# Two of twelve score blocks are masked by VectorE instead of by a penalty matmul

**Profile.** The page is one execution under the profiler, slowest core; times in us unless marked ns, Lnnn a source line. Parts: engine busy times, 40 slices in busy tenths (PEclk is TensorE's granted clock), DMA queues, the critical chain, the costliest instruction groups (busy, mean ns, idle before and its releaser), DMA issues.

```text
span 811.7 us, 18593 instructions
## 1 busy us (share of the span) xinstructions
PE 775.6 (96%) x4461; PEld 609.0 (75%) x4525; DVE 648.2 (80%) x3415; ACT 673.9 (83%) x1173; POOL 380.9 (47%) x450
## 2 busy tenths in 40 slices
PE   7999999899789999999999999889999999999997
PEld 4545566565566888888888888667888888888886
DVE  3888878632958999999999999119999999999982
ACT  3776645445989999999999999589999999999995
POOL 0002143342435565656565666125565656565552
PEclk9999999999799999999999999999999999999999
DMA  6000002000000000000000000000000000000000
GB/s 180 1 0 1 1 0 58 1 0 0 17 1 8 11 11 11 10 19 10 10 10 16 13 10 12 14 0 8 11 13 16 13 10 10 13 16 10 6 12 11
DMA packets 23482, 11.60 MB, mean 14 GB/s; under 512 B 2428, under 2 KB 23312, under 8 KB 23440
## 3 DMA queue, kind: packets, MB, share of 16 engines
q1 hardware_dynamic: 23440, 11.11, 4.9%
HBM read 4.81 MB, written 2.10 MB: 9 GB/s over the span
## 4 chain that ended last, share of the span: by engine, by line
PE 82%; DVE 10%; ACT 4%; issue 3%; POOL 1%; DMA 0%; DVEq 0%; POOLq 0%; ACTq 0%
PE ps L557 27%; PE ps L554 13%; PE ps L852 12%; PE ps L858 8%; PE ps L894 7%; PE ps L781 3%; PE ps L820 2%; PE ps L822 2%; PE ps L821 2%; DVE arena L1319 1%; PE ps L697 1%; PE ps L774 1%; PE ps L775 1%; PE ps L773 1%; ACT arena L1167 1%
## 5 line engine op out<-in xcount | busy, mean ns | idle before, releaser
L557 PE MATMUL ps<-ident,arena 128*128 128x128 f32 x1901 | 289.8, 274 | 5.1 <-DMA arena<-in_x 4.7
L1174 ACT ACTIVATE arena<-ps,arena 128x512 f32<-128x512 f32 x384 | 277.3, 722 | 1.3 <-PE ps L858 1.3
L1167 ACT ACTIVATE arena<-ps,arena 128x512 bf16<-128x512 f32 x384 | 274.7, 716 | 2.2 <-PE ps L852 1.4
L557 PEld LDWEIGHTS ps<-ident,arena 128*128 128x128 f32 x1901 | 238.4, 141 | 44.6 <-issue 7.6
L852 PE MATMUL ps<-sel,att_lo 128*128 128x512 f32 x384 | 191.7, 500 | 1.6 <-ACT arena L1174 1.2
L488 POOL TENSOR_TENSOR arena<-arena 128x512 f32<-128x512 f32 x128 | 131.7, 1051 | 104.5 <-DVE arena L1533 100.1
L1601 DVE SCALAR_TENSOR_TENSOR arena<-ps,arena 128x512 f32<-128x512 f32 x128 | 95.8, 749 | 49.0 <-PE ps L554 47.2
L497 POOL TENSOR_TENSOR arena<-arena 128x512 f32<-128x512 f32 x64 | 81.8, 1279 | 104.2 <-DVE arena L1601 104.2
L858 PE MATMUL ps<-arena,neg_ident 128*128 128x512 bf16 x320 | 122.4, 383 | 1.6 <-ACT arena L1167 1.6
L852 PEld LDWEIGHTS ps<-sel,att_lo 128*128 128x128 f32 x384 | 73.1, 191 | 19.7 <-ACT arena L1174 14.4
L894 PEld LDWEIGHTS ps<-up,arena 128*128 128x128 f32 x512 | 76.1, 191 | 8.3 <-DVE arena L1608 2.0
(11 more groups left out here) (202 smaller groups left out, 1341.9 us busy)
## 6 DMA issues: line engine op xcount, KB each, us to landing
arena<-in_x SPq DMA_DIRECT2D x4, 512.0 KB, 5.7
arena<-xnT SPq DMA_DIRECT2D x32, 64.0 KB, 1.9
arena<-x2T SPq DMA_DIRECT2D x32, 64.0 KB, 1.8
out<-arena SPq DMA_DIRECT2D x32, 64.0 KB, 1.5
w<-in_W SPq DMA_DIRECT2D x2, 256.0 KB, 5.8
up<-in_table_up SPq DMA_DIRECT2D x1, 512.0 KB, 6.5
arena<-in_table_down SPq DMA_DIRECT2D x1, 512.0 KB, 3.6
arena<-in_ffn_wq SPq DMA_DIRECT2D x1, 512.0 KB, 5.2
```

The source lines that it names most:

```text
L557: return mm(dst, src, idn, is_transpose=True, start=start, stop=stop, skip_group_check=True)
L1167: f(pen[n % 2], ps[:, n % RING, :], ACT.Relu, bias=cutb[q][:, h:h + 1], scale=-BIG).then_inc(S["a_pen"], 1)
L1174: f(mexp[n % 2], ps[:, n % RING, :], ACT.Exp, bias=nbias[q][:, h:h + 1]).then_inc(S["a_exp"], 1)
```

**Starting point.**

- median of 3 runs: 812.77 us (811.33 to 817.42)
- profiled execution: 813.57 us, span 811.7 us
- TensorE matmul busy: 775.6 us, 96% of the span
- ScalarE busy: 673.9 us, 83%
- VectorE busy: 648.2 us, 80%
- GpSimd busy: 380.9 us, 47%
- chain that ended last: PE 82%, DVE 10%, ACT 4%, issue 3%

**Task.**

```python
sim = jnp.einsum('pbnhd,hkpd->pbnhk', q, keys)
sx, ix = jax.lax.top_k(sim[0], TOPK)
sy, iy = jax.lax.top_k(sim[1], TOPK)
all_scores = (sx[..., :, None] + sy[..., None, :]).reshape(B, N, HEADS, TOPK * TOPK)
scores, pk = jax.lax.top_k(all_scores, TOPK)
...
h = jax.nn.gelu(h, approximate=False) * jax.nn.softmax(scores, axis=-1)
out = jnp.einsum('bnhk,bnhkd->bnd', h, wu)
```

**Change tried.** Blocks 5 and 9 of the twelve (E_BLOCKS) get no penalty: ScalarE takes their exponential right from the scores (e_weight), and VectorE multiplies it in place by the mask "score at least tau" (e_cut). The bank and the turn of such a block wait for e_cut. The two copies of turned parts (parts_out) go from VectorE to ScalarE, which does them where it took the exponentials of blocks 5 and 9. Counters of the other ten blocks are renumbered, and 20 more empty semaphore steps stand ahead of VectorE's code (LOOP_ALIGN).

```diff
+E_BLOCKS = (5, 9)
+C_BLOCKS = tuple(n for n in range(2 * NA) if n not in E_BLOCKS)
+NE, NC = len(E_BLOCKS), len(C_BLOCKS)
...
-LOOP_ALIGN = 35
+LOOP_ALIGN = 55
...
+        eexp = wk(HALF)
...
+            def free_after(t, n):
+                t, n = (t - 1, n + 2 * NA) if n < 0 else (t, n)
+                if n in E_BLOCKS:
+                    need(pe, S["e_cut"], t * NE + E_BLOCKS.index(n) + 1)
+                else:
+                    need(pe, S["a_exp"], t * NC + C_BLOCKS.index(n) + 1)
...
             def a_fill(t, q, n):
...
-                need(pe, S["a_exp"], t * (2 * NA) + n - RING + 1)
+                free_after(t, n - RING)
                 mm(ps[:, n % RING, :], splitT[q][:, h, :], sel[:, hf * HALF:(hf + 1) * HALF],
-                   start=True, stop=False, skip_group_check=True).then_inc(S["a_fill"], 1)
+                   start=True, stop=n in E_BLOCKS, skip_group_check=True).then_inc(S["a_fill"], 1)
...
             def tile(t, q, first):
                 for n in range(2 * NA):
-                    a_penalty(t, q, n)
+                    if n not in E_BLOCKS:
+                        a_penalty(t, q, n)
...
+            def e_weight(t, q, n):
+                h, k = A_HEADS[n % NA], E_BLOCKS.index(n)
+                act.wait_ge(S["a_fill"], t * (2 * NA) + n + 1)
+                turned_after(t, E_BLOCKS[k - 1] - (0 if k else 2 * NA))
+                f(eexp, ps[:, n % RING, :], ACT.Exp, bias=nbias[q][:, h:h + 1]).then_inc(S["e_exp"], 1)
+
+            def parts_out(t, q, part):
+                act.wait_ge(S["sp_turned"], 2 * t + part + 1)
...
+                f(splitT[q][:, 4 * part:4 * part + 4, :].rearrange("p h t -> p (h t)"), ps[:, 3, :],
+                  ACT.Identity).then_inc(S["sp_evac"], 1)
...
-                    a_cut(t, q, n)
-                    if n:
+                    if n in E_BLOCKS:
+                        e_weight(t, q, n)
+                    else:
+                        a_cut(t, q, n)
+                    if n - 1 in E_BLOCKS:
+                        if comes(t + 1):
+                            parts_out(t + 1, 1 - q, E_BLOCKS.index(n - 1))
+                    elif n:
                         a_weight(t, q, n - 1)
...
+            def e_cut(t, q, k):
+                n = E_BLOCKS[k]
+                h = A_HEADS[n % NA]
+                dve.wait_ge(S["e_exp"], t * NE + k + 1)
+                v.scalar_tensor_tensor(out=eexp, in0=ps[:, n % RING, :], scalar=tau[q][:, h:h + 1], in1=eexp,
+                                       op0=ALU.is_ge, op1=ALU.mult).then_inc(S["e_cut"], 1)
...
                     pairs8(nxt, r)
-                    parts_out(nxt, r, 0)
+                e_cut(t, q, 0)
+                if more:
                     pairs_drop8(nxt, r)
...
                     weight_sum(nxt, r)
-                    parts_out(nxt, r, 1)
+                e_cut(t, q, 1)
```

More of the change, by code:

```diff
@@ L296, in program @@
             "xn_in0", "xn_in1", "x2_in0", "x2_in1", "sim_mm", "sim_evac", "split_ok", "sp_turned", "sp_evac", "tau_ok", "gap_ok", "gap_exp",
-            "sum_ok", "ln_ok", "bias_ok", "uv_sub", "uv_exp", "a_fill", "a_pen", "a_acc", "a_exp", "a_turned",
+            "sum_ok", "ln_ok", "bias_ok", "uv_sub", "uv_exp", "a_fill", "a_pen", "a_acc", "a_exp", "e_exp", "e_cut", "a_turned",
             "d_fill", "d_wgt", "d_cut", "d_sum", "d_turned", "ct_used", "out_mm", "var_ok", "rstd_step", "rstd_ok",
@@ L850, in a_fill @@
                     pe.wait_ge(S["sp_evac"], 2 * t + 1)
-                need(pe, S["a_exp"], t * (2 * NA) + n - RING + 1)
+                free_after(t, n - RING)
                 mm(ps[:, n % RING, :], splitT[q][:, h, :], sel[:, hf * HALF:(hf + 1) * HALF],
-                   start=True, stop=False, skip_group_check=True).then_inc(S["a_fill"], 1)
+                   start=True, stop=n in E_BLOCKS, skip_group_check=True).then_inc(S["a_fill"], 1)
             def a_penalty(t, q, n):
-                pe.wait_ge(S["a_pen"], t * (2 * NA) + n + 1)
-                mm(ps[:, n % RING, :], neg_ident[:, :], pen[n % 2],
+                pe.wait_ge(S["a_pen"], t * NC + C_BLOCKS.index(n) + 1)
+                mm(ps[:, n % RING, :], neg_ident[:, :], pen[C_BLOCKS.index(n) % 2],
                    start=False, stop=True, skip_group_check=True).then_inc(S["a_acc"], 1)
@@ L871, in a_turn @@
                     need(pe, S["ct_used"], 2 * t + hf - 1)
-                pe.wait_ge(S["a_exp"], t * (2 * NA) + n + 1)
-                sum_up(mexp[n % 2], hf, n % NA == 0, False).then_inc(S["a_turned"], 1)
+                if n in E_BLOCKS:
+                    pe.wait_ge(S["e_cut"], t * NE + E_BLOCKS.index(n) + 1)
+                    src = eexp
+                else:
+                    pe.wait_ge(S["a_exp"], t * NC + C_BLOCKS.index(n) + 1)
+                    src = mexp[C_BLOCKS.index(n) % 2]
+                sum_up(src, hf, n % NA == 0, False).then_inc(S["a_turned"], 1)
             def d_fill(t, q, k):
@@ L1165, in a_cut, with turned_after @@
                 act.wait_ge(S["a_fill"], t * (2 * NA) + n + 1)
-                need(act, S["a_acc"], t * (2 * NA) + n - 1)
-                f(pen[n % 2], ps[:, n % RING, :], ACT.Relu, bias=cutb[q][:, h:h + 1],
+                need(act, S["a_acc"], t * NC + C_BLOCKS.index(n) - 1)
+                f(pen[C_BLOCKS.index(n) % 2], ps[:, n % RING, :], ACT.Relu, bias=cutb[q][:, h:h + 1],
                   scale=-BIG).then_inc(S["a_pen"], 1)
+            def turned_after(t, n):
+                t, n = (t - 1, n + 2 * NA) if n < 0 else (t, n)
+                need(act, S["a_turned"], t * (2 * NA) + n + 1)
+            def e_weight(t, q, n):
[5 more added lines that the diff above has]
+                act.wait_ge(S["sp_turned"], 2 * t + part + 1)
+                need(act, S["a_fill"], 2 * NA * (t - 1))
+                need(act, S["d_fill"], 2 * ND * (t - 1))
+                f(splitT[q][:, 4 * part:4 * part + 4, :].rearrange("p h t -> p (h t)"), ps[:, 3, :],
+                  ACT.Identity).then_inc(S["sp_evac"], 1)
             def a_weight(t, q, n):
[L1171 to L1174, removed]
+                h, k = A_HEADS[n % NA], C_BLOCKS.index(n)
+                act.wait_ge(S["a_acc"], t * NC + k + 1)
+                turned_after(t, C_BLOCKS[k - 2] - (0 if k >= 2 else 2 * NA))
+                f(mexp[k % 2], ps[:, n % RING, :], ACT.Exp, bias=nbias[q][:, h:h + 1]).then_inc(S["a_exp"], 1)
             def gap_exp(t):
```

**After the run.** The edit hardly moved the run time (-0.34%).

The kernel after takes 810.25 us (median, 808.34 to 813.78), measured beside 812.88 us for the kernel before: a ratio of 0.9966, with a 95% interval of 0.9951 to 0.9981. That is 2.6 us, where 12 us were forecast, and the time lies outside the range of 797 to 809 us. The profiled execution took 813.57 us (span 811.8 us), as long as that of before (span 811.7 us), and its loop began later: the first score matmul starts at 242.96 us, before at 240.47 us.

What follows compares the result with a forecast made beforehand. The prediction took TensorE to bound the 32-tile loop: 0.43 us less a tile gives 13.8 us, or 799 us; with some 2 us taken off for waits it predicted 801 us, range 797 to 809 us.

Steps and rivals of the forecast that it cites:

- TensorE's saving: Loop tile: penalty matmuls of blocks 5 and 9 stand in the chain with 0.21 and 0.22 us; removal saves 0.43 us.
- 15.89 us for the tile: Loop after the change: TensorE's work for one tile, down by 0.43 us from 16.32 us.
- the comparison of busy times: Loop tile: VectorE at 15.36 us and ScalarE both stay under TensorE's 15.89 us, ScalarE by only 0.2 us.
- the way to a slower kernel: VectorE's wait for ScalarE twice a tile: at 0.7 us each, tile 16.76 us, kernel about 827 us; slower by over 1%: 0.08.
- mask for copy is nearly an even exchange: VectorE, each tile: two copies of 686 ns go, two masked multiplies of 749 ns come, adding 0.13 us.
- off some 2 us: Short slots near a tile's end: TensorE now and then waits for ScalarE or VectorE; some 2 us taken off the gain.
- 13.8 us: Whole loop: full gain of 32 tiles times 0.43 us, which would give 799 us.
- TensorE's own pace: Loop before the change: TensorE sets the pace, its matmuls without gaps in the chain, one tile 16.32 us.

**Why the prediction was wrong.**

- **The main cause.** The exchange (VectorE's mask in place of the penalty matmul for two blocks of a tile, the two copies moved to ScalarE) took 0.43 us of TensorE's work out of every tile, and an ordinary tile, away from the ends of the loop's two halves, stayed at 16.42 us, because VectorE's run through the tile, handed on by ScalarE's waits, already ended as late as TensorE could use it. The run, from VectorE's masked product on the scores of slot 3 (TensorE has a slot for each of a tile's twelve blocks, 0 to 11) to the sum of the weights, takes 8.27 us before and 8.33 us after (means over the ordinary tiles); from the logarithm behind it to the score matmul of slot 11 it is 2.62 us before, 2.53 us after, and 2.62 us where the kernel before leaves out the two penalties and nothing else. The kernels with VectorE's work cut by some 0.8 us a tile (four of eight replacements in one of its searches left out) show what this costs: there the same exchange shortens the ordinary tile from 16.22 to 15.91 us and is worth 10.55 us (794.43 against 804.98 us, 1.3%), while with VectorE's full work it shortens the ordinary tile by nothing and was worth 2.6 us (810.25 against 812.88 us).
- **TensorE's saving.** The forecast took 0.21 and 0.22 us for the two penalties from the chain. That was right: from score matmul to score matmul, slots 5 and 9 went from 1.56 and 1.45 us to 1.35 and 1.23 us. Its 15.89 us for the tile that would result was reached, 15.91 us, but only with VectorE shortened, and from a kernel before that then took 16.22 us and not 16.32.
- **The step that failed** was the comparison of busy times: VectorE at 15.36 us a tile and ScalarE at some 15.68 us are both under TensorE's 15.89 us, therefore neither would hold TensorE by much. A sum of busy time leaves out the pauses that an engine can't fill. VectorE starts its run when TensorE's scores of slot 3 are there, goes through searches, cuts and masks to the sum of the weights, and only then can ScalarE take the logarithm; ScalarE has this in its fixed list ahead of the penalty for block 10, and TensorE waits for that penalty. Slots 5 and 9 lie inside that stretch, so what TensorE saved there it waited for in slots 10 and 11: they grew from 1.33 and 0.89 us to 1.56 and 1.06 us. ScalarE's idle time ahead of that logarithm was there before, 6.1 us in 12 tiles, and grew only to 7.3 us; what is new is that TensorE now comes early enough to wait for what lies behind it: its waits for penalties, of which the view lists none before, are 4.2 us in the same 12 tiles. The chain after leaves TensorE from slot 4 to slot 10 in every second tile.
- **The exchange itself cost nothing that matters.** Leaving the two penalties out of the kernel before, with the copies on VectorE as they were and no mask in place of the penalties, gave 812.76 us beside 814.59 us (0.9983, 0.9959 to 1.0008), and the same tile of 16.42 us. The new wait of VectorE for an exponential, which the forecast named as the way to a slower kernel, is there: 0.9 us over 6 waits in 12 tiles. It was priced at 0.7 us twice a tile and came to 0.075 us a tile. The chain does enter VectorE by this wait in every second tile, but the run behind it is only 0.06 us longer than before.
- **Moving the copies off VectorE was needed.** With the copies put back on VectorE beside the masks the kernel took 834.0 us, 17.17 us a tile. The forecast's view that mask for copy is nearly an even exchange on VectorE was right: its busy time in 160 us of the loop rose by 2.1 us, some 0.2 us a tile, where 0.13 us were forecast.
- **What "off some 2 us" should have been.** The forecast did allow for waits in the short slots near the end of a tile. The place was right and the size was off: it allowed 2 us in all, and the waits took 0.43 us a tile, all that was gained, which over 32 tiles is the whole 13.8 us that the forecast started from.
- **What was taken for TensorE's own pace** before was in part VectorE's: the kernel before, with VectorE shortened, ran 0.9917 (0.9896 to 0.9937) of its time, its tile 16.22 instead of 16.42 us. A chain that shows TensorE without gaps at one tile doesn't say how far behind the next limit stands.
- **Where ScalarE waits can't be mended one by one.** With the sum of the weights put ahead of the fourth masked product, slots 10 and 11 fell to 1.32 and 0.78 us, and slot 0 rose from 1.38 to 1.81 us: TensorE came earlier to slot 0, and there GpSimd's shift still waited for VectorE's biases, and ScalarE's factors for the shift. The kernel took 807.2 us.
- **What stays open.** With VectorE shortened, the exchange gives 0.31 us a tile and not 0.43; slots 0 and 1 are 0.07 and 0.05 us longer than in the kernel before so shortened, where ScalarE issues back to back. That this is ScalarE's own limit is argued, not tried. The 20 empty semaphore steps that the change adds ahead of VectorE's code were not tried alone. And how much of the 2.6 us is the exchange's is open: in the two profiled runs 1.65 us lie in one tile, the first of the second half of the loop, where TensorE's granted clock was 0.51 for 3.4 us before and 1.00 after; 1.64 us of the 10.55 us with VectorE shortened lie there too, by the same difference. The ordinary tiles, all at the upper clock, don't hang on it.

The Trainium skill (Perfetto Trace Analysis, Identifying the Most-Contended Engine) advises to optimize the engine of highest occupancy first, with MFU or weight-load time as TensorE's measure. Of 160 us in the loop before, TensorE was busy 159.22 us with matmuls and 136.53 us with weight loads, ScalarE 153.69 us and VectorE 149.31 us, so by neither measure does VectorE come first. Yet some 0.8 us a tile taken off VectorE alone gave the kernel before 0.8%, and 0.43 us a tile taken off TensorE alone 0.2%, inside the noise (0.9983, 0.9959 to 1.0008). For these two engines the measurement goes against the rule, as the engines held one another in a ring; ScalarE, first by the weight-load measure, was not shortened alone.

**What to carry to other kernels.**

When three engines are each over nine tenths busy in a loop, don't set their busy sums against one another: follow one trip round the ring (which result of which engine starts the run, which wait at its end lets the first engine go on), and see whether the work that is taken out lies inside the trip or outside of it. Work taken out inside the stretch where another engine runs beside it can come back as a wait at the stretch's end, as it did here. Where an engine has a fixed list, one wait in it for a late engine delays everything behind, so look at ScalarE's idle time ahead of small instructions too (here a logarithm of 8 numbers for each token), not only ahead of large ones. That idle time alone doesn't tell what it costs: in 12 tiles it was 6.1 us before and 7.3 us after, and it was still 5.9 us in the kernel after with VectorE shortened, whose tile is the shortest. What tells is whether TensorE waits for what stands behind it.

**What was not expected of the hardware.**

The matmul count of both pages is 4461, though 64 matmuls were taken out: the page of before records 320 of the 384 penalty matmuls, but all 384 of their weight loads. Matmul busy time fell by 0.7 us, weight loads by 11.4 us. A comparison of matmul counts or busy times would have said that nothing was removed. And two profiled runs of the same length can differ by 1.65 us in a single tile through 3.4 us at the lower clock, so a difference in one tile is to be held against the granted clock there before the change is given credit for it.
